# Attention in slots of two tiles, and a warm-up of fp32 ones

### Which function is being tuned?

```python
tokens = einsum('bnd,ed->bne', patchify(x, 16), W) + b          # 36 tokens of 768 values
h = concatenate([cls, tokens], axis=1) + pos_embedding          # (32, 37, 256)

paths = sigmoid(h @ Wp + bp)                                    # 8 heads, depth 5
agree = pq * pk + (1 - pq) * (1 - pk)
sim = cumprod(agree, axis=-1).sum(axis=-1) / 5
attn = softmax(where(causal_mask, -inf, sim), axis=-1)
h = layernorm(h + (attn @ (h @ Wv)) @ Wo)

y = silu((layernorm(h) * gamma + beta) @ dequant(fc1_q) + b1)   # 256 -> 1024
h = layernorm(h + 0.5 * (y @ dequant(fc2_q) + b2))              # 1024 -> 256
```

### What was edited?

The 11 attention tiles are taken in six slots: five pairs and a single one. In a slot both tiles' phi are transposed, both score, and the pair before is weighed, first the sums and the values of both; the loops and dictionaries are gone, and every engine's work is listed one by one. For this `signs`, `phi` and `recip` have two buffers, `probs` four, `values` six; tiles of a pair stand side by side in the banks; the odd tile is weighed in `bank_w`, the even one in `bank_p`; the normed rows are transposed into `bank_s`. The phi of a pair is copied to `phi_q` and `phi_k` by one instruction each. The warm-up is six fp32 products of ones, 128x128, in place of ten bf16 products of zeros, 128x256, and the transpose of the subset weights stands ahead of the last of them.

```diff
 
 
 
-    KEEP_BUSY = 10
-    WARM = 256
...
-        phi_q = sb("phi_q", [128, HG, R])
-        phi_k = sb("phi_k", [128, HG, R])
-        probs = sb("probs", [128, HQ, HG, R])
-        values = [sb(f"values{i}", [128, D]) for i in range(2)]
-        recip = sb("recip", [128, HG, R])
+        signs = [sb(f"signs{i}", [128, H, SIGNS]) for i in range(2)]
+        phi = [sb(f"phi{i}", [128, H, NA * NB]) for i in range(2)]
+        phi_q = sb("phi_q", [128, 2, HG, R])
+        phi_k = sb("phi_k", [128, 2, HG, R])
+        probs = [sb(f"probs{i}", [128, HQ, HG, R]) for i in range(4)]
+        values = [sb(f"values{i}", [128, D]) for i in range(6)]
+        recip = [sb(f"recip{i}", [128, HG, R]) for i in range(2)]
         ctxT = sb("ctxT", [128, E2, NTOK])
         wo = sb("wo", [128, E2, D])
...
+
+        def context_of(t, n):
+            return by_group((bank_w if t % 2 else bank_p)[:, 0:HG * R], n)
+
+        def turned(b, e, w):
+            return bank_s[:, b % 2, e * 128:e * 128 + w]
 
         def weights_of(c, ih, e):
...
             def keep_busy():
                 pe.wait_ge(warm_set, 1)
                 for i in range(KEEP_BUSY):
-                    mm(bank_z[:, (i % 2) * WARM:(i % 2 + 1) * WARM], warm[:, 0:128], warm[:], start=True, stop=True)
+                    if i == KEEP_BUSY - 1:
+                        turn_weights_of_subsets()
+                    mm(bank_z[:, (i % 4) * 128:(i % 4 + 1) * 128], warm[:], warm[:], start=True, stop=True)
             def values_and_signs(t):
...
+                elif t % 2 or t == 0:
+                    pe.wait_ge(values_ready, t)
                 else:
-                    pe.wait_ge(phi_copied, t)
+                    pe.wait_ge(phi_copied, p)
                 mm(bank_p[0:n, 0:D + HD], hT[:, 0, columns(t)], wvp[:, 0, :], start=True, stop=False)
                 mm(bank_p[0:n, 0:D + HD], hT[:, 1, columns(t)], wvp[:, 1, :], start=False, stop=False)
                 mm(bank_p[0:n, D:D + HD], each_token[:, 0:n], bias_parts[:], start=False, stop=True).then_inc(proj_psum, 1)
 
             def turn_phi(t):
-                n = rows(t)
+                n, p = rows(t), t // 2
                 pe.wait_ge(phi_ready, t + 1)
-                pe.wait_ge(values_ready, t + 1)
-                flat = phi[:].rearrange("p h s -> p (h s)")
+                pe.wait_ge(values_ready, min(2 * p + 2, TILES))
+                if p > 1:
+                    pe.wait_ge(ctxT_ready, 2 * (p - 2) + 1)
+                flat = phi[t % 2][:].rearrange("p h s -> p (h s)")
                 for g in range(HG):
-                    last = pe.transpose(bank_p[:, g * R:g * R + n], flat[0:n, g * 128:(g + 1) * 128], ident[0:n, 0:n])
+                    at = (t % 2) * HG * R + g * R
+                    last = pe.transpose(bank_p[:, at:at + n], flat[0:n, g * 128:(g + 1) * 128], ident[0:n, 0:n])
                 last.then_inc(phi_psum, 1)
 
             def score(t):
-                n = rows(t)
-                pe.wait_ge(phi_copied, t + 1)
-                if t > 0:
-                    pe.wait_ge(exp_ready, t)
-                if t - 1 in HIDDEN_AT:
-                    pe.wait_ge(act_ready, 4 * HIDDEN_AT[t - 1] + 4)
+                n, p = rows(t), t // 2
+                pe.wait_ge(phi_copied, p + 1)
+                if p > 0:
+                    pe.wait_ge(exp_ready, 2 * p)
+                if p == 3:
+                    pe.wait_ge(act_ready, 4)
+                if p == 4:
+                    pe.wait_ge(act_ready, 8)
+                if p == 5:
+                    pe.wait_ge(act_ready, 12)
                 for g in range(HG):
...
+            def weigh_sums(t):
                 n = rows(t)
                 pe.wait_ge(probs_ready, t + 1)
-                if t == 0:
+                if t % 2:
                     pe.wait_ge(hT_ready, 2 * E2)
+                    if t > 1:
+                        pe.wait_ge(ctxT_ready, t - 1)
                 else:
-                    pe.wait_ge(ctxT_ready, t)
-                if t == FIRST_SUM_AT:
-                    pe.wait_ge(res_ready, 1)
-                sums = by_group(bank_w[:, HG * R:2 * HG * R], n)
+                    pe.wait_ge(phi_copied, min(t // 2 + 2, PAIRS))
+                    pe.wait_ge(values_ready, min(t + 6, TILES))
+                    if t == TILES - 1:
+                        pe.wait_ge(ctxT_ready, t - 1)
                 for i in range(HQ):
-                    mm(sums[32 * i:32 * (i + 1)], ones_keys[0:n, :], probs[0:n, i, :, 0:n], start=True, stop=True)
+                    mm(sums_of(t, n)[32 * i:32 * (i + 1)], ones_keys[0:n, :], probs[t % 4][0:n, i, :, 0:n], start=True,
+                       stop=True)
+
+            def weigh_values(t):
+                n = rows(t)
                 for g in range(HG):
                     for i in range(HQ):
                         h = HQ * g + i
-                        last = mm(bank_w[32 * i:32 * (i + 1), g * R:g * R + n], values[t % 2][0:n, h * DH:(h + 1) * DH],
-                                  probs[0:n, i, g, 0:n], start=True, stop=True)
+                        last = mm(context_of(t, n)[32 * i:32 * (i + 1), g], values[t % 6][0:n, h * DH:(h + 1) * DH],
+                                  probs[t % 4][0:n, i, g, 0:n], start=True, stop=True)
                 last.then_inc(ctx_psum, 1)
+
+            def weigh(p):
+                for t in tiles_of(p):
+                    weigh_sums(t)
+                for t in tiles_of(p):
+                    weigh_values(t)
...
             def turn_normed(b):
                 w = width(b)
                 pe.wait_ge(n2_ready, b + 1)
+                if b < OUTS - 2:
+                    pe.wait_ge(exp_ready, (6, 8, 10, TILES)[b // 2])
+                else:
+                    pe.wait_ge(act_ready, 4 * (OUTS // 2 - 2) + b % 2 + 1)
                 for e in range(E2):
-                    last = pe.transpose(bank_o[:, e * 128:e * 128 + w], n2[b % 2][0:w, e * 128:(e + 1) * 128], ident[0:w, 0:w])
+                    last = pe.transpose(turned(b, e, w), n2[b % 2][0:w, e * 128:(e + 1) * 128], ident[0:w, 0:w])
                 last.then_inc(n2T_psum, 1)
 
...
-                    elif p == 1:
-                        pe.wait_ge(exp_ready, 6)
-                    elif p == 2:
-                        pe.wait_ge(exp_ready, 9)
-                    else:
-                        pe.wait_ge(exp_ready, TILES)
+                    pe.wait_ge(exp_ready, (6, 8, 10, TILES, TILES)[p])
...
             keep_busy()
-            pe.wait_ge(ident_set, 2)
-            turn_weights_of_subsets()
             first_products()
...
+            values_and_signs(1)
             pe.wait_ge(weight_ready, 1)
-            project(1, 1, at=range(0, 4))
-            for a in range(LAST):
...
+            project(1, 1)
+
+            turn_phi(0)
+            turn_phi(1)
+            project(2, 0, at=range(0, 3))
+            values_and_signs(2)
+            project(2, 0, at=range(3, KT))
+            values_and_signs(3)
+            score(0)
+            score(1)
+            pe.wait_ge(hT_ready, 2 * E2)
+            project(2, 1, at=range(0, 4))
+
+            turn_phi(2)
+            turn_phi(3)
+            project(2, 1, at=range(4, KT))
+            pe.wait_ge(hT_ready, 2 * E2 + 1)
+            project(3, 0, at=range(0, 1))
+            values_and_signs(4)
+            project(3, 0, at=range(1, 4))
+            values_and_signs(5)
+            score(2)
+            score(3)
+            weigh(0)
+            project(3, 0, at=range(4, KT))
+            pe.wait_ge(hT_ready, 3 * E2)
+            project(3, 1, at=range(0, 2))
+
+            turn_phi(4)
+            turn_phi(5)
+            attention_out(0)
+            project(3, 1, at=range(2, 3))
+            values_and_signs(6)
+            project(3, 1, at=range(3, 5))
+            values_and_signs(7)
+            attention_out(1)
+            score(4)
+            score(5)
+            weigh(1)
+            turn_normed(0)
+            turn_normed(1)
+            project(3, 1, at=range(5, KT))
+            hidden_layer(0)
+            attention_out(2)
+
+            turn_phi(6)
+            turn_phi(7)
+            first_feed_forward_out()
+            values_and_signs(8)
+            sum_first_z()
+            attention_out(3)
+            values_and_signs(9)
+            score(6)
+            score(7)
+            weigh(2)
+            feed_forward_out(1, 0)
+            turn_normed(2)
+            feed_forward_out(1, 1)
+            turn_normed(3)
+            attention_out(4)
+            hidden_layer(1)
+
+            turn_phi(8)
+            turn_phi(9)
+            feed_forward_out(2, 0)
+            values_and_signs(10)
+            feed_forward_out(2, 1)
+            score(8)
+            score(9)
+            weigh(3)
+            turn_normed(4)
+            feed_forward_out(3, 0)
+            attention_out(5)
+
+            turn_phi(10)
+            feed_forward_out(3, 1)
+            turn_normed(5)
+            hidden_layer(2)
```

(339 more changed lines are left out.)

134 lines of the change are left out of this document (49 added, 85 removed).

### Where does the old version spend its time?

One profiled execution on the slowest core, in us unless ns is written; L12 is line 12 of the kernel. 1 busy time (PEld: TensorE's weight loads), 2 busy tenths in 40 slices (PEclk: granted clock), 3 DMA queues, 4 the chain that ended last, 5 costly groups with the idle time before them and its releaser, 6 DMA issues.

```text
span 145.7 us, 2690 instructions
## 1 busy us (share of the span) xinstructions
PE 139.6 (96%) x1026; PEld 109.3 (75%) x1026; DVE 73.1 (50%) x147; ACT 56.1 (38%) x124; POOL 47.1 (32%) x125
## 2 busy tenths in 40 slices
PE   6999999999999999999999999999999999999970
PEld 4667777757769866788787778878888878788850
DVE  3202243839779477781295977129674046420241
ACT  3000151314356473664664176466064512235000
POOL 6300111425054064751272165027342033620022
PEclk9999999999999999999999999999999999999998
DMA  4999999100000000001000100100010000110011
GB/s 139 343 401 410 365 427 412 52 0 4 0 2 0 0 9 0 14 0 36 0 0 4 36 0 4 36 0 0 0 41 13 23 0 0 41 36 0 0 38 36
DMA packets 4386, 10.64 MB, mean 73 GB/s; under 512 B 630, under 2 KB 1942, under 8 KB 3862
## 3 DMA queue, kind: packets, MB, share of 16 engines
q1 hardware_dynamic: 4224, 10.43, 18.7%
q10 hardware_dynamic: 150, 0.05, 0.1%
HBM read 9.26 MB, written 1.21 MB: 72 GB/s over the span
## 4 chain that ended last, share of the span: by engine, by line
PE 91%; DVE 4%; DMA 2%; POOL 1%; issue 1%; POOLq 0%
PE bank_s L511 22%; PE bank_z L543 19%; PE bank_z L411 10%; PE bank_p L426 5%; PE bank_s L448 4%; PE bank_w L463 3%; PE bank_p L427 3%; PE bank_o L482 3%; PE bank_o L483 3%; PE bank_w L467 3%; PE bank_w L543 2%; PE bank_o L489 2%; DMA first<-in_first 2%; PE bank_w L411 2%; PE bank_p L436 2%; PE bank_p L393 2%
## 5 line engine op out<-in xcount | busy, mean ns | idle before, releaser
L511 PE MATMUL bank_s<-hnT,w 128*128 128x256 f32 (+1 forms) x160 | 32.9, 364 | 0.0
L511 PEld LDWEIGHTS bank_s<-hnT,w 128*128 128x128 f32 x160 | 28.7, 190 | 3.8 <-ACT hnT L669 0.4
L543 PE MATMUL bank_z<-w,act 128*128 128x256 f32 x128 | 30.0, 381 | 0.0
L543 PEld LDWEIGHTS bank_z<-w,act 128*128 128x128 f32 x128 | 23.5, 190 | 3.0
L659 ACT ACTIVATE act<-bank_s,columns_sb 128x256 f32<-128x256 f32 (+1 forms) x40 | 16.1, 454 | 18.5 <-PE bank_s L511 18.5
L331 POOL TENSOR_TENSOR rstd<-var,exponents 128x3 f32<-128x3 f32 (+1 forms) x10 | 8.7, 870 | 37.1 <-DVE var L758 37.0
L745 DVE RECIPROCAL recip<-bank_w 128x222 f32<-128x222 f32 (+1 forms) x11 | 16.4, 1494 | 1.0 <-PE bank_w L467 1.0
L411 PE MATMUL bank_z<-xT,first 128*128 128x288 f32 x60 | 16.4, 415 | 0.0
L641 ACT ACTIVATE phi_q<-bank_p 128x222 f32<-128x222 f32 (+1 forms) x11 | 3.9, 351 | 27.4 <-PE bank_p L436 27.4
L752 DVE BATCH_NORM_STATS2 stats<-bank_o 128x6 f32<-128x256 f32 (+1 forms) x10 | 4.3, 430 | 17.8 <-PE bank_o L483 17.7
L411 PEld LDWEIGHTS bank_z<-xT,first 128*128 128x128 f32 x60 | 10.9, 190 | 3.0
(11 more groups left out here) (103 smaller groups left out, 192.5 us busy)
## 6 DMA issues: line engine op xcount, KB each, us to landing
xT<-in_patches SPq DMA_DIRECT2D x9, 288.0 KB, 7.6
q<-in_fc_q SPq DMA_DIRECT2D x2, 1024.0 KB, 13.1
s<-in_fc_scales SPq DMA_DIRECT2D x2, 1024.0 KB, 15.4
out<-fin SPq DMA_DIRECT2D x9, 128.0 KB, 1.7
first<-in_first SPq DMA_DIRECT2D x2, 544.0 KB, 6.5
first<-in_first SPq DMA_DIRECT2D x2, 272.0 KB, 3.1
wvp<-in_wvp SPq DMA_DIRECT2D x1, 296.0 KB, 7.9
wo<-in_wo SPq DMA_DIRECT2D x1, 256.0 KB, 8.4
```

The lines of the kernel that those rows point to most:

```text
L511: last = mm(block[:, i], w1[:, e, f * 128:(f + 1) * 128], hnT[p % 2][:, e, 0:n], start=(e == 0), stop=(e == E2 - 1))
L543: last = mm(z_bank(b)[0:w, 0:D], act2[:, f, in_pair(b)], w2[:, f, :], start=(f == 0), stop=(f == FB - 1))
```

### What were the times without the change?

| | |
|---|---|
| median of 3 runs | 147.29 us (146.68 to 147.31) |
| the profiled execution | 147.44 us, its span 145.7 us |
| TensorE matmuls (PE) | busy 139.6 us, 96% |
| TensorE weight loads (PEld) | busy 109.3 us, 75% |
| VectorE (DVE), ScalarE (ACT), GpSimd (POOL) | 50%, 38%, 32% |
| chain that ended last | PE 91%, DVE 4%, DMA 2%, POOL 1% |
| granted TensorE clock, mean | 0.995 |

### What was expected?

TensorE was taken to set the end, at 96% of the span. Terms of -2.7, -0.2, -0.2, +1.1 and +1.0 gave -1.0, and 0.6 more came off: 147.3 becomes 145.7 us, range 142.9 to 147.9.

### Did it help?

Slower: a run takes 2.1% more time than it did.

The change made the kernel slower: 150.12 us median (149.49 to 150.24) against 147.14 us, a ratio of 1.021 (1.017 to 1.025). The forecast was 145.7 us, with a range of 142.9 to 147.9.

The account below looks back on a forecast made before the run.

Parts of the forecast that it names:

- Pairs save changes of operation on TensorE: Small work of the 11 tiles on TensorE: pairs halve the changes of operation, 0.25 us a tile, 2.7 us at best.
- 0.8 more from waits that fall away: TensorE's waits: 0.2 us for the 11 waits becoming 6, and 0.6 us for single waits, mainly for the normed rows.
- The warm-up brings 0 to 0.3 us: Start of TensorE: faster first passes could mostly only wait for a DMA until 7.8 us; 0.2 us taken as gain.
- The third hidden layer waits 1.1 us behind its transposes: Third hidden layer on TensorE: directly after its transposes, two ScalarE copies (0.82 us) and their signals are bare, about 1.1 us.
- The transposes wait for the exponentials 0.5 us in two slots: Transposes of normed rows into the score banks: wait for both exponentials of a pair, 0.5 us in two slots, 1.0 us.
- New waits cost 2.1 us in all: TensorE's added waits: 1.1 us at the third hidden layer and 1.0 us at the transposes of the normed rows.
- The way to the other side: The fixed order makes TensorE wait 0.5 us more for VectorE or ScalarE in each of six slots, giving 148.7 us.

### Why was the prediction wrong?

The main cause of the slower kernel is the order of work in the new lists, not the pairs. TensorE, which hardly waited before, lost 6.3 us in seven places, most of it waiting for rows and columns that VectorE finished late, against 3.5 us that it saved. Three places of VectorE's list reordered, with not one instruction taken away, brought the time from 150.1 to 147.2 us, that of the kernel before; one more move of two halves of the second layer on TensorE, with the fitting moves on VectorE, brought it to 145.9 us, still with pairs.

Point by point, where a distance is the time from the start of one run of matmuls to the start of the next:

- **Pairs save changes of operation on TensorE: right, in size too.** Forecast were 2.7 us at best, and 0.8 more from waits that fall away, 3.5 in all. Measured by distances, transposes, scores, weighing and projection of a tile went from 2.88 to 2.58 us where tiles are paired, 3.1 us over all 11 tiles, and the rest of TensorE's list saved 0.4: 3.5 in all.
- **The warm-up brings 0 to 0.3 us: right.** Alone it gave 147.15 against 147.31 us, which the interval doesn't tell from nothing. The first passes run at the fast pace sooner, and TensorE then waits for the second piece of the inputs, which it could use at 7.1 to 7.95 us in the five traces.
- **The third hidden layer waits 1.1 us behind its transposes: right.** From transposes to hidden layer are 1.33 us, where 0.25 is their own time. With half a second layer put between them the wait was gone.
- **The transposes wait for the exponentials 0.5 us in two slots: right in kind.** It happened in two slots, 0.35 us in each.
- **New waits cost 2.1 us in all: this is the step that failed.** By distances they cost 6.3 us. The difference of 4.2 us is nearly the whole of the miss, 150.1 against 145.7. The forecast looked at TensorE's list for neighbours that depend on each other, and put nothing down, and gave no reason for it, for normed rows and ctxT (the columns of the attention's result) that VectorE brings late. The waits it named took 1.8 us; 3.7 us went to waits for the normed rows and for ctxT that it didn't name, and 0.9 to two more for ScalarE's copies.

How a half idle engine comes late is seen in its own rows. It does its list in order. At 64.4 us VectorE was done with a block's normed rows and next in its list were sign products that GpSimd delivered 2.05 us later; the reciprocal behind them, 1.54 us long and already supplied, started at 66.78, and the output projection waited for its result until 68.80. With the reciprocal ahead of the products it started at 64.51 and that wait vanished. Near 107 us it was the reverse: a reciprocal and product (1.87 us to the next start) that nobody needed yet stood ahead of the statistics of the seventh block, which began at 109.01 us, and TensorE came to its transposes 1.2 us too early. With the statistics put first they began at 106.46 us and that wait vanished too. The Trainium skill has it as a rule (TensorE: Matmul & The Clock Gate, "Architectural detail: the array is 16× 32×32, not 1× 128×128"): VectorE and ScalarE are strict FIFO, only TensorE pulls weight loads ahead; by that rule no later ready work can fill such a hole, and the trace agrees, as the reciprocal supplied since 63.4 us started at 66.78.

The way to the other side that the forecast named was half a microsecond more of waiting for VectorE or ScalarE in each of six slots, with a time of 148.7 us; all ways to a slower kernel had a chance of 0.16. That is near what happened, but not the same: the first two slots lost nothing, and the seven places behind them lost 0.3 to 1.7 us each. What argued for such waits was at hand. From the output projection of a block to its transposes VectorE needs its statistics, aggregate and variance (0.43, 0.18, 0.22 us), GpSimd the power (0.87) and VectorE the product (0.54), in all 2.4 us with the signals. Behind one projection the new list has only half a second layer and one phi transpose, 1.9 us, and 0.6 us of waiting followed there in each of the three kernels with pairs.

What stays open: the kernel with all four moves still has 2.0 us of such waits on TensorE's matmuls, and whether another order would take them away wasn't tried. The four moves were not run one by one.

### What carries over to other kernels?

When a bottleneck engine's list is rewritten, check for each result it takes the distance to the work that makes it against the whole chain behind that result, and where that work stands in the other engine's list: here an engine that was busy half the time was late where something not yet ready, or not yet needed, stood ahead. Grouping small work of the same form did save, 0.30 us a tile, but it drew filler work together, and the steps that leaned on it lost their cover. Before a change is judged by its time, count its waits: a reordering without any work removed was worth 2.9 of 150 us here.

### What did the hardware show besides?

Small products on GpSimd took far longer where VectorE worked on a large one. After the change the sign product of 16 columns has a median of 0.213 us and once took 1.49:

```profile
42.44 1.49 POOL L321 TENSOR_TENSOR signs<-signs 111x16 f32<-111x16 f32 x1
```

```profile
42.80 1.06 DVE L883 TENSOR_TENSOR probs<-probs,allowed 111x888 f32<-111x888 f32 x1
```

It ends at 43.93, just after VectorE's at 43.86. The power ahead of it (1.59 us against a median of 0.92) started at 40.71, within VectorE's product of the tile before (40.49 to 41.55). Both lie in the chain that led to the 1.7 us lost near 48 us. The stretch itself is older than the change. In the kernel before, the last sign product of a tile took 1.14 or 1.15 us in five of the eleven tiles, each time begun within 0.02 us of VectorE's large product, and TensorE waited for none of them:

```profile
44.27 1.15 POOL L326 TENSOR_TENSOR signs<-signs 111x16 f32<-111x16 f32 x1
```

```profile
44.26 1.07 DVE L740 TENSOR_TENSOR probs<-probs,allowed 111x888 f32<-111x888 f32 x1
```

The Trainium skill (SBUF — State Buffer, "SBUF: two separate sides") has the two engines share a port pair that the one that starts first, a GpSimd instruction or a VectorE instruction with two SBUF inputs, holds for its whole length. The rows of the kernel before fit it: VectorE starts first and GpSimd ends 0.09 us behind it. The product at 42.44 us fits only in its end, as by its row it began 0.36 us ahead of VectorE's; spans on GpSimd are rough. No run here took VectorE's product away, so its share in the loss isn't shown.
